# Moving the group turns of a state-space scan on VectorE, GpSimd and TensorE, and the start of a cross-attention

## The chip, the cores and the metric

The kernel runs on one core of one Trainium2 chip. The metric is the device time of one execution in microseconds. TensorE is called PE here, VectorE DVE, ScalarE ACT, GpSimd POOL and SyncE SP.

## The reference

One decoder layer over 2048 tokens of 256 numbers, in three parts, each behind a layernorm and added to its input:

```python
x = x + mamba2(layernorm(x), ...)            # 64 heads of 64, state 128, convolution over 4 tokens
x = x + cross_attention(layernorm(x), ctx)   # 16 query heads, 4 key/value heads, 64 context tokens
x = x + mixture_of_experts(layernorm(x))     # 8 experts, top 2, and 2 shared ones

# the end of mamba2, which the change is about:
g = (y + D * xs) * silu(z)                   # y from the scan; the gate
var = mean(g * g, axis=-1)                   # over all 4096 channels of a token
out = (g * rsqrt(var + EPS) * norm_w) @ W_out.T

# the start of cross_attention:
q = rmsnorm(xn @ Wq + bq); k = rmsnorm(ctx @ Wk + bk); v = ctx @ Wv + bv
out = softmax(q @ k.T * scale + mask) @ v @ Wo
```

## The kernel before

The kernel is a row of blocks, each with one instruction stream per engine; an engine takes its own stream strictly in order and waits on semaphores. Between blocks all engines wait for each other.

**The scan** (`mamba_scan`) works on 128 tiles: 4 groups of 512 tokens (`NG`), and in each group 32 tiles of 128 channels (`NCT`). Tile n is channel tile n % 32 of group n // 32. The result of a group is scaled per token by the root of the mean of squares over all 32 tiles, so at the end of a group, the turn, a chain runs over four engines:

- POOL's `product` (L607) makes gT from the gated value, ACT squares it, POOL's `add_square` (L618) adds the squares up in g_sum;
- PE's `sums` (L859) adds g_sum over the channels into ps_s;
- DVE's `add_out` reads it (`sum_mean`, L769) into r_out, POOL's `root` (L623, L625) raises it to the power -1/2, and DVE adds ps_out, times that root, to xres in four instructions (L774, `x_added`);
- PE's `out_proj` of the next group's first tile (L851) waits for `x_added`, as it writes ps_out afresh.

For one iteration n the streams are, in order:

- PE: `transposes(n)` (L827, of xs), `x_proj(n + 2)`, `z_proj(n + 1)` (L808), `out_proj(n - 1)`, `scan(n)` (L839); after the first tile of a group `sums` of the group before.
- DVE: `gate(n - 1)` (L764), `x_times_dt(n)` (L754, reads the transposes), `conv_x(n + 1)` (three taps, L723), at the first tile of a group `add_out` of the group before, then `matrices(n + 1)` (L735), `silu_x(n + 1)` (L741), `silu_z(n + 1)` (L748).
- ACT: `scale_x(n + 1)`, `gaps(n + 2)`, `tanh_x(n + 1)`, `square(n - 1)`, `tanh_z(n + 1)`, `decays(n + 2)`.
- POOL: `product(n)`, `add_square(n - 1)`; at the last tile of a group also `add_square(n)` and `root`.

In the last iteration ACT also rounds the query weights (`wq_high`, L687). After its loop DVE subtracts the rounded from the raw ones (L796, two instructions of 2048 columns) and only then does `gate(127)` and the last `add_out`. PE fills its end with `context_keys(0)` to `(3)` (L873), the keys of the cross-attention.

**The cross-attention** begins on PE with a wait for six small memsets of POOL (`consts_done`), then `values(0)` to `(2)` (L1540), `ln_T(0)` (L1401, transposes of the normalised x), eight `q_pair(0, n)` (L1419) with `values(3)` after the second, the transposes of the keys, `sum_squares(0)`, eight `value_weights(0, n)` (L1488), `scores_T` (L1459), `sum_T(0)` (L1439), `ln_T(1)`, `scores(0, 0)` (L1471). ACT copies `xT_high(0)` (L1098) behind `v_out(1)`, DVE then makes `xT_low` (L1242), for which `q_pair` waits. From `sum_T` DVE makes `q_mean` (L1260), POOL the root of 32 columns (L1073), and DVE's first softmax instruction (L1279) needs that root and the scores. Eight batches of 256 tokens follow, and after them the block of the experts.

## Time and profile before

| | us |
|---|---|
| median of 3 runs | 1741.13 (1740.04 to 1750.29) |
| the profiled execution | 1741.51 |
| its span, first to last instruction | 1739.7 |
| the scan, first to last gate | 117.6 to 977.6 |
| the block of the cross-attention starts | 987.9 |
| the experts start, about | 1305 |

In the rows below the first number is the start in us from the beginning of the span, the second the busy time of the merged instructions, then engine, line, operation, what is written from what is read, the shape and the count. In brackets: how long the engine stood idle before it, and what ended that.

### The profile page before, as it was taken

To read this page: it belongs to the slowest core of one execution; us is meant where nothing else is said; L and a number is where in the kernel's file an instruction comes from. 1 tells how busy PE (TensorE), PEld (TensorE's weight loads), DVE (VectorE), ACT (ScalarE), POOL (GpSimd) and SP (SyncE) were. 2 spreads that over 40 slices of the span, in tenths; PEclk is the share of its full clock that TensorE was granted. 3 is DMA by queue.
4 is the path that set the end of the run, shared out by engine and by line. 5 is a ranking of instruction groups with operands and counts; after the bars stand their busy time and mean duration, and the time that the engine had idled before them with its cause. 6 is when DMAs were issued, how large, how long until landed. Compare 5 with 4: busy or idle time off the path is not lost. (4 is left out here: it accounts for less than half of the span.)

```text
span 1739.7 us, 28893 instructions
## 1 busy us (share of the span) xinstructions
PE 1615.6 (93%) x9892; PEld 1292.0 (74%) x9892; DVE 1308.3 (75%) x2046; ACT 1222.3 (70%) x2531; POOL 599.8 (34%) x469
## 2 busy tenths in 40 slices
PE   5469999899998999989999889999977999999999
PEld 3357777677776777767777567778756889999888
DVE  7859999899998999989999756666666633333355
ACT  4669999799997999989999466655644423434331
POOL 1414343333433334333433421113111655333570
PEclk9689999999999999999999999999989999999999
DMA  7956444344443444434443100000104232223231
GB/s 301 392 219 241 170 152 164 127 165 164 152 170 121 170 157 159 162 130 163 155 168 146 54 1 1 1 1 1 46 1 164 79 137 89 89 91 137 76 105 45
DMA packets 74269, 220.31 MB, mean 127 GB/s; under 512 B 8849, under 2 KB 29585, under 8 KB 72465
## 3 DMA queue, kind: packets, MB, share of 16 engines
q1 hardware_dynamic: 68464, 192.38, 30.2%
q0 software_dynamic: 5664, 26.09, 4.2%
q8 instruction: 84, 1.38, 0.3%
q14 instruction: 57, 0.46, 0.1%
HBM read 184.62 MB, written 33.82 MB: 126 GB/s over the span
## 5 line engine op out<-in xcount | busy, mean ns | idle before, releaser
L607 POOL TENSOR_TENSOR m_gT<-m_gy,m_zs 128x512 f32<-128x512 f32 x128 | 165.4, 1293 | 554.0 <-DVE m_gy L764 554.0
L723 DVE SCALAR_TENSOR_TENSOR m_xc<-banks,k_cw,m_xc 128x510 f32<-128x510 f32 (+2 forms) x384 | 285.6, 744 | 20.5 <-ACT m_xc L642 11.4
L808 PE MATMUL banks<-pair_hi,m_wxz 128*128 128x512 f32 x680 | 245.0, 411 | 0.6 <-DMA m_wxz<-w_split 0.6
L851 PE MATMUL m_ps_out<-k_won,m_gT 128*128 128x256 f32 x1024 | 242.1, 379 | 2.5 <-POOL m_gT L607 2.5
L735 DVE TENSOR_TENSOR m_mat<-m_mat,k_cbm 128x768 f32<-128x768 f32 x256 | 232.6, 950 | 2.0 <-ACT m_mat L663 2.0
L851 PEld LDWEIGHTS m_ps_out<-k_won,m_gT 128*128 128x128 f32 x1024 | 193.8, 190 | 35.7 <-POOL m_gT L607 4.6
L839 PE MATMUL m_ps_y<-m_mat,m_xdt 128*64 128x256 f32 (+1 forms) x2048 | 194.7, 332 | 0.0
L663 ACT ACTIVATE m_mat<-m_mat 128x1536 f32<-128x1536 f32 x128 | 188.5, 1473 | 0.1
L839 PEld LDWEIGHTS m_ps_y<-m_mat,m_xdt 128*64 128x64 f32 x2048 | 126.8, 136 | 79.5 <-issue 42.5
L654 ACT ACTIVATE m_mat<-m_a_all,k_cum 128x256 f32<-128x256 f32 x340 | 170.7, 502 | 0.6 <-PE m_ps_y L839 0.6
L618 POOL TENSOR_TENSOR m_g_sum<-m_g_sum,m_g_sq 128x512 f32<-128x512 f32 x124 | 162.2, 1308 | 4.5 <-ACT m_g_sq L669 4.4
L808 PEld LDWEIGHTS banks<-pair_hi,m_wxz 128*128 128x128 f32 x680 | 130.0, 191 | 29.8 <-DMA m_wxz<-w_split 1.3
L2307 PE MATMUL f_gu<-f_room,f_gT_hi 128*128 x468 | 141.3, 363 | 2.4 <-issue 2.4
L2160 DVE TENSOR_TENSOR f_h<-f_silu,f_gu 128x256 f32<-128x256 f32 (+1 forms) x117 | 44.1, 377 | 129.6 <-PE f_ps_hT L2317 107.4
L808 PE MATMUL banks<-pair_lo,m_wxz 128*128 128x512 f32 x340 | 136.0, 400 | 0.0
L656 ACT ACTIVATE m_mat<-m_a_all,k_cum 128x128 f32<-128x128 f32 x340 | 134.1, 395 | 0.0
L808 PE MATMUL banks<-pair_hi,k_w_first 128*128 128x512 f32 x344 | 127.6, 411 | 6.6 <-PEq L73 6.6
L675 ACT ACTIVATE m_th<-m_xc 128x512 f32<-128x512 f32 x128 | 80.6, 630 | 41.5 <-DVE m_xc L723 27.0
L1073 POOL TENSOR_TENSOR a_q_r<-a_q_ve,a_neg_half 128x32 f32<-128x32 f32 x8 | 43.4, 5427 | 187.7 <-DVE a_q_ve L1260 187.7
L642 ACT ACTIVATE m_xc<-banks,logits,k_cw 128x512 f32<-128x512 f32 x128 | 98.3, 768 | 13.2 <-PE banks L808 13.2
L827 PE MATMUL banks<-ident,m_xs 128*128 128x128 f32 x512 | 85.9, 291 | 21.9 <-DVE m_xs L741 21.9
L764 DVE SCALAR_TENSOR_TENSOR m_gy<-m_xs,logits,m_ps_y 128x512 f32<-128x512 f32 x128 | 95.6, 747 | 11.3 <-PE m_ps_y L839 3.1
(305 smaller groups left out, 3676.7 us busy)
## 6 DMA issues: line engine op xcount, KB each, us to landing
m_wxz<-w_split SPq DMA_DIRECT2D x85, 512.0 KB, 3.2
m_a_all<-a_by_head SPq DMA_DIRECT2D x85, 512.0 KB, 4.2
k_w_first<-w_split SPq DMA_DIRECT2D x43, 512.0 KB, 3.2
k_a_first<-a_by_head SPq DMA_DIRECT2D x43, 512.0 KB, 4.2
w_split<-p_w_hl SPq DMA_DIRECT2D x16, 1024.0 KB, 9.7
raw<-in_w_gate_up POOLq DMA_DIRECT2D x9, 1280.0 KB, 6.6
raw<-in_w_xz SPq DMA_DIRECT2D x16, 512.0 KB, 7.2
raw<-in_w_down POOLq DMA_DIRECT2D x9, 640.0 KB, 7.8
```

The source lines that it names most:

```text
L607: pool.tensor_tensor(gT[:, n % 2, :], gy[:, n % 2, :], zs[:, n % 2, :], ALU.mult).then_inc(g_done, 1)
L618: pool.tensor_tensor(g_sum[:, g % 2, :], g_sum[:, g % 2, :], g_sq[:, n % 2, :], ALU.add)\
L642: act.activation(xc[:, n % 2, :], ps_x[n % 2][:, :], ACT.Identity, bias=cb[:, c:c + 1], scale=cw[:, c, TAPS - 1:TAPS]).then_inc(x_scaled, 1)
L654: act.activation(mat[:, u, h, b * TRI:b * TRI + SEQ], a_all[u][:, h, b * SEQ:(b + 1) * SEQ], ACT.Relu, bias=cum[:, t, head:head + 1], scal ...
L656: last = act.activation(mat[:, u, h, b * TRI + SEQ:(b + 1) * TRI], a_all[u][:, h, b * SEQ + P:(b + 1) * SEQ], ACT.Relu, bias=cum[:, t + 1, ...
L663: act.activation(mat[:, n % 3], mat[:, n % 3], ACT.Exp, scale=-1.0).then_inc(exp_done, 1)
L723: dve.scalar_tensor_tensor(out=out[:, :, k:], in0=ps[:, :, 0:SEQ - k], scalar=cw[:, c, TAPS - 1 - k:TAPS - k], in1=out[:, :, k:], op0=ALU. ...
L735: dve.tensor_tensor(mat[:, u, h, :], mat[:, u, h, :], cbm[:, g * BG:(g + 1) * BG, :].rearrange("p b t -> p (b t)"), ALU.mult)\
L808: last = pe.matmul(ps[:, :], w, a, start=m == 0, stop=m == len(terms) - 1)
L839: last = pe.matmul(ps_y[h * HD:(h + 1) * HD, b * SEQ + at:(b + 1) * SEQ], xdt[:, 2 * b + half, h * HD:(h + 1) * HD], mat[:, u, h, b * TRI ...
L851: last = pe.matmul(ps_out[:, q * HID:(q + 1) * HID], gT[:, n % 2, q * P:(q + 1) * P], won[:, c, :], start=c == 0 and q % 2 == 0, stop=c == ...
L2307: last = pe.matmul(ps_gu[m % 4][:, 0:2 * (i1 - i0)], a, w, start=q == 0, stop=q == len(terms) - 1)
```

## The change

- **Turns inside the scan.** `add_out` is split: the reading of ps_s becomes `mean_out`, which DVE does one tile later, behind `gate` of the new group's first tile and ahead of `x_times_dt`; the four additions follow behind the taps of that tile. POOL's `root` goes one iteration later, ahead of that iteration's `product`. In that "turned" tile PE does `scan(n)` ahead of `out_proj(n - 1)`.
- **End of the scan.** The last tile is turned on PE, too. The weight subtraction becomes four halves: one ahead of `gate(127)`, three behind it. POOL does `add_square(126)` ahead of `product(127)`. The last `sums` go ahead of `context_keys(2)`.
- **Cross-attention.** PE's wait for the memsets goes to `sum_squares(0)`; `ln_T(0)` goes ahead of `values(2)`, `xT_high(0)` ahead of `v_out(1)`; `sum_T(0)` goes behind the second `value_weights`, `q_mean(0)` behind the second `vw_high`; `ln_T(1)` goes ahead of `scores_T(0, .)`, `xT_high(1)` ahead of their copies. Waits for `wq_split` count to four in place of two.

```diff
--- before.py
+++ after.py
@@ -625,12 +625,17 @@
                 pool.tensor_tensor(r_out[:], r_out[:], neg_half[:, 0:TPG], ALU.pow).then_inc(r_done, 1)
 
             for n in range(N):
-                product(n)
+                if n % NCT == 1 and n > 1:
+                    root(n // NCT - 1)
+                if n < N - 1:
+                    product(n)
                 if n % NCT > 0:
                     add_square(n - 1)
+                if n == N - 1:
+                    product(n)
                 if n % NCT == NCT - 1:
                     add_square(n)
-                    root(n // NCT)
+            root(NG - 1)
 
         @block.scalar
         def _(act):
@@ -764,9 +769,11 @@
                 dve.scalar_tensor_tensor(out=gy[:, n % 2, :], in0=xs[:, n % 2, :], scalar=d_ch[:, c:c + 1],
                                          in1=ps_y[:, :], op0=ALU.mult, op1=ALU.add).then_inc(gy_done, 1)
 
-            def add_out(g):
+            def mean_out(g):
                 dve.wait_ge(sum_ready, g + 1)
                 dve.tensor_scalar(r_out[:], ps_s[:, 0:TPG], 1.0 / (NCT * P), None, ALU.mult).then_inc(sum_mean, 1)
+
+            def add_out(g):
                 dve.wait_ge(r_done, g + 1)
                 dve.wait_ge(out_ready, (g + 1) * NCT)
                 for q in range(TPG):
@@ -780,22 +787,32 @@
             silu_x(0)
             silu_z(0)
             for n in range(N):
+                turned = n % NCT == 1 and n > 1
                 if n >= 1:
                     gate(n - 1)
+                if turned:
+                    mean_out(n // NCT - 1)
                 x_times_dt(n)
                 if n + 1 < N:
                     conv_x(n + 1)
-                if n % NCT == 0 and n > 0:
+                if turned:
                     add_out(n // NCT - 1)
                 if n + 1 < N:
                     matrices(n + 1)
                     silu_x(n + 1)
                     silu_z(n + 1)
-            for k in range(KK):
+            def wq_low(k, half):
+                cols = slice(half * TOK // 2, (half + 1) * TOK // 2)
                 dve.wait_ge(wq_copied, k + 1)
-                dve.tensor_tensor(xT_lo[:, k, :], wq_raw[:, k, :], xT_hi[:, k, :].bitcast(F32), ALU.subtract)\
+                dve.tensor_tensor(xT_lo[:, k, cols], wq_raw[:, k, cols], xT_hi[:, k, cols].bitcast(F32), ALU.subtract)\
                     .then_inc(wq_split, 1)
+
+            wq_low(0, 0)
             gate(N - 1)
+            wq_low(0, 1)
+            wq_low(1, 0)
+            wq_low(1, 1)
+            mean_out(NG - 1)
             add_out(NG - 1)
 
         @block.tensor
@@ -885,15 +902,18 @@
                     z_proj(n + 1)
                 if n == N - 1:
                     context_keys(0)
-                if n >= 1:
+                turned = n % NCT == 1 and n > 1 or n == N - 1
+                if n >= 1 and not turned:
                     out_proj(n - 1)
                 scan(n)
+                if turned:
+                    out_proj(n - 1)
                 if n % NCT == 0 and n > 0:
                     sums(n // NCT - 1)
             context_keys(1)
             out_proj(N - 1)
+            sums(NG - 1)
             context_keys(2)
-            sums(NG - 1)
             context_keys(3)
 
 
@@ -1045,7 +1065,7 @@
             for dst, src in ((qn_row[:], qn.partition_broadcast(P)), (kn_row[:], kn.partition_broadcast(P)),
                              (mask_sb[:], mask), (wr[:].rearrange("p k e -> p (k e)"), router_w)):
                 sp.dma_start(dst, src).then_inc(rows_loaded, 16)
-            sp.wait_ge(wq_split, KK)
+            sp.wait_ge(wq_split, 2 * KK)
             sp.dma_start(raw[:, 0:NH * HID], wo).then_inc(wo_loaded, 16)
             sp.wait_ge(vw_ready, NP * HP)
             for dst, src, loaded in next_weights:
@@ -1151,8 +1171,8 @@
 
             act.wait_ge(bias_loaded, 16 * 2)
             v_out(0)
+            xT_high(0)
             v_out(1)
-            xT_high(0)
             v_out(2)
             for n in range(HP):
                 q_out(0, n)
@@ -1165,9 +1185,9 @@
             ss_copy(0)
             for n in range(HP):
                 vw_low(0, n)
+            xT_high(1)
             for i in range(NU):
                 sT_copy(0, i)
-            xT_high(1)
             def f_high(b):
                 act.wait_ge(f_T_ready, b + 1)
                 if b >= 1:
@@ -1363,7 +1383,8 @@
                                   k_r[:, p].unsqueeze(2).broadcast_to([P, NKV, D]), ALU.mult).then_inc(k_scaled, 1)
             for n in range(HP):
                 vw_high(0, n)
-            q_mean(0)
+                if n == 1:
+                    q_mean(0)
             for b in range(NB):
                 if b + 1 < NB:
                     xT_low(b + 1)
@@ -1534,7 +1555,6 @@
                         last = pe.matmul(ps_m[:, q * E:(q + 1) * E], a, w, start=m == 0, stop=m == len(terms) - 1)
                 last.then_inc(logits_ready, 1)
 
-            pe.wait_ge(consts_done, 2 + QUAD)
             def values(v):
                 for k in range(KK):
                     last = pe.matmul(ps_v[v], wv_sb[:, k, v * D:(v + 1) * D], cT[:, k, :], start=k == 0, stop=k == KK - 1)
@@ -1542,9 +1562,9 @@
 
             values(0)
             values(1)
+            ln_T(0)
             values(2)
-            ln_T(0)
-            pe.wait_ge(wq_split, KK)
+            pe.wait_ge(wq_split, 2 * KK)
             for n in range(HP):
                 q_pair(0, n)
                 if n == 1:
@@ -1556,13 +1576,15 @@
                     last = pe.transpose(ps_k[p][:, v * P:(v + 1) * P], k_tok[:, p, v * D:(v + 1) * D], ident)
                 last.then_inc(kT_ready, 1)
             pe.wait_ge(v_done, NKV)
+            pe.wait_ge(consts_done, 2 + QUAD)
             sum_squares(0)
             for n in range(HP):
                 value_weights(0, n)
+                if n == 1:
+                    sum_T(0)
+            ln_T(1)
             for i in range(NU):
                 scores_T(0, i)
-            sum_T(0)
-            ln_T(1)
             scores(0, 0)
             for b in range(NB):
                 more = b + 1 < NB
```

## Rows read from the trace of the kernel before

**Rows 1.** The page: busy us, share and instructions of each engine.
```profile
PE 1615.6 (93%) x9892; PEld 1292.0 (74%) x9892; DVE 1308.3 (75%) x2046; ACT 1222.3 (70%) x2531; POOL 599.8 (34%) x469
```

**Rows 2.** Busy time by stretch: stretch, length, engines, PEclk, DMA.
```profile
core 0: us, PE busy (x) PEld busy (x) DVE busy (x) ACT busy (x) POOL busy (x), PEclk, DMA share, GB/s
315.01:321.58 6.57, 6.57 (x41) 5.07 (x42) 6.43 (x9) 6.44 (x15) 2.54 (x2) 1.00 0.38 130
321.58:342.82 21.24, 15.51 (x89) 12.23 (x90) 14.63 (x23) 13.57 (x28) 6.38 (x6) 0.84 0.29 106
990.00:993.20 3.20, 3.20 (x5) 1.32 (x4) 2.03 (x5) 1.05 (x2) 0.06 (x1) 0.52 0.66 155
1040.80:1044.20 3.40, 3.34 (x15) 3.34 (x16) 3.33 (x4) 1.84 (x7) 0.00 (x0) 0.51 0.02 5
```

**Rows 3.** Timeline of an ordinary tile of the scan.
```profile
314.89 0.66 PE L827 MATMUL banks<-ident,m_xs 128*128 128x128 f32 x4
315.68 0.68 DVE L754 TENSOR_TENSOR m_xdt<-banks,k_dt 128x512 f32<-128x512 f32 x1
315.84 1.29 POOL L607 TENSOR_TENSOR m_gT<-m_gy,m_zs 128x512 f32<-128x512 f32 x1 [4.04 <-DVE m_gy L764]
316.28 2.30 DVE L723 SCALAR_TENSOR_TENSOR m_xc<-banks,k_cw,m_xc 128x510 f32<-128x510 f32 x3
...
318.19 1.89 PE L851 MATMUL m_ps_out<-k_won,m_gT 128*128 128x256 f32 x8
```

**Rows 4.** Timeline of the first turn.
```profile
328.04 0.97 PEld L859 LDWEIGHTS m_ps_s<-k_ones,m_g_sum 128*128 128x128 f32 x8 [0.17 <-issue]
...
329.13 0.16 DVE L769 TENSOR_SCALAR m_r_out<-m_ps_s 128x4 f32<-128x4 f32 x1 [3.98 <-PE m_ps_s L859]
...
330.77 1.66 DVE L774 SCALAR_TENSOR_TENSOR xres<-m_ps_out,m_r_out,xres 128x256 f32<-128x256 f32 x4 [1.48 <-POOL m_r_out L625]
...
334.82 1.11 PE L827 MATMUL banks<-ident,m_xs 128*128 128x128 f32 x4 [5.73 <-DVE m_xs L741]
```

**Rows 5.** Timeline of the scan's end.
```profile
970.21 1.88 PE L873 MATMUL banks<-xn_ffn 128*128 128x512 f32 x4
...
970.99 1.27 POOL L607 TENSOR_TENSOR m_gT<-m_gy,m_zs 128x512 f32<-128x512 f32 x1 [3.89 <-DVE m_gy L764]
...
971.43 6.27 DVE L796 TENSOR_TENSOR pair_lo<-raw,pair_hi 128x2048 fp32r<-128x2048 f32 x2
972.23 3.32 POOL L618 TENSOR_TENSOR m_g_sum<-m_g_sum,m_g_sq 128x512 f32<-128x512 f32 x1
...
974.25 1.52 PE L839 MATMUL m_ps_y<-m_mat,m_xdt 128*64 128x256 f32 x16
...
984.11 1.96 PE L873 MATMUL banks<-xn_ffn 128*128 128x512 f32 x4
...
985.92 1.66 DVE L774 SCALAR_TENSOR_TENSOR xres<-m_ps_out,m_r_out,xres 128x256 f32<-128x256 f32 x4 [1.47 <-POOL m_r_out L625]
```

**Rows 6.** Timeline of the cross-attention's start.
```profile
987.86 0.12 POOL L1056 MEMSET a_neg_half<- 128x32 f32 x1 [1.98 <-POOLq L533]
...
988.44 5.40 PE L1540 MATMUL a_ps_q<-xn_ffn 128*128 128x512 f32 x8 [2.37 <-POOL a_which L1060]
...
994.97 0.14 PEld L1401 LDWEIGHTS a_ps_m<-ident,a_xn 128*128 128x128 f32 x1 [0.24 <-issue]
...
997.45 0.36 PE L1419 MATMUL a_ps_q<-a_xT_hi,pair_hi 128*128 128x256 f32 x1 [1.46 <-issue]
```

**Rows 7.** Timeline from the q sums to the first softmax.
```profile
1026.99 0.44 PE L1439 MATMUL a_ps_m<-ident,a_ss 128*128 128x128 f32 x2
...
1027.73 5.43 POOL L1073 TENSOR_TENSOR a_q_r<-a_q_ve,a_neg_half 128x32 f32<-128x32 f32 x1 [20.90 <-DVE a_q_ve L1260]
...
1028.27 1.04 PE L1471 MATMUL banks<-ident,a_sT 128*128 128x128 f32 x8
...
1033.27 1.23 DVE L1279 TENSOR_TENSOR a_s<-banks,a_q_r 128x1024 f32<-128x1024 f32 x1 [3.48 <-POOL a_q_r L1073]
...
1040.86 0.58 PE L1419 MATMUL a_ps_q<-a_xT_hi,pair_hi 128*128 128x256 f32 x1 [3.69 <-ACT a_q_sq L1113]
```

## The prediction, made blind

> **What bounds the kernel now.** I read the busy shares first: PE is at work 93% of the span, no other engine over 75% [rows 1]. So the question is where PE stands, or runs at half clock. Cutting the scan at the starts of successive gates (the gate is DVE's instruction that takes ps_y) gives that. An ordinary tile lasts 6.57 us, and PE is busy for all 6.57 of it at a granted clock of 1.00 (2.4 GHz), with DVE at 6.43 and ACT at 6.44 [rows 2]. PE sets the pace there, with 0.14 us to spare on DVE. The stretch over a change of token group, from gate(31) to gate(33), lasts 21.24 us where two tiles make 13.14, and the clock is 0.84 [rows 2]. So a turn costs 8.10 us. The other two turns inside the scan repeat it.
>
> The timeline of that stretch says why. PE's sums start at 328.04; DVE reads them at 329.13 after standing 3.98 us; it stands 1.48 us more for POOL's root; the four additions start at 330.77; and PE gets its next transposes, those of tile 33, at 334.82 after 5.73 us with nothing to do [rows 4]. A chain PE, DVE, POOL, DVE, PE is walked while the other work waits in DVE's queue behind it. After a rest PE is slow: the two stretches of the cross-attention that follow rests of 2.37 and 3.69 us [rows 6, 7] show granted clocks of 0.52 and 0.51 [rows 2], that is 1.2 GHz.
>
> **Interior turns (three).** From the ordinary tile I take lags that I then lay along the new order. Transposes to the multiply by dt: 314.89 to 315.68, 0.79; gate to product on POOL, 0.83 (315.01 is the gate). That multiply to the taps: 0.60. Taps: 2.30, the next instruction starting 0.08 before their end, so 2.22. Transposes to the output projection, which comes after both projections: 3.30 [rows 3].
>
> Scan(32), and with it gate(32) and the sums at 328.04, come as before up to the sums, because DVE now goes on with the matrices and silus of tile 33 while PE runs. The sums hold PE 0.97 us, then 0.17 of issue [rows 3, 4], so the transposes of tile 33 start at 329.18 and not at 328.04. DVE does gate(32), then the mean at 329.13 as before (0.16 us), and waits for the transposes: multiply at 329.97, taps at 330.57, additions at 332.79. From the start of the additions to the next transposes the old trace takes 330.77 to 334.82, 4.05 us [rows 4], and the same instructions stand there now; so the transposes of tile 34 start at 336.84. Without a turn they would start at 328.04 + 6.57 = 334.61. The turn costs 2.23 us in place of 8.10: **5.87 each, 17.6 for three**.
>
> What is queued behind what: the root on POOL now stands behind product(32), which starts 0.83 after its gate and takes 1.29 [rows 3]; gate(32) is due at 328.16, so product ends near 330.3. The way from mean to additions took 1.64 with the root in it [rows 4], so the root is in by about 331.9, 0.9 before the additions want it. If that cover went, up to 1.64 would come back per turn. On PE the turned tile has scan(33) ahead of out_proj(32): the latter must wait until the additions have emptied ps_out, at 332.79 + 1.66 = 334.45. PE reaches it at 329.18 + 3.30 for the projections plus 1.5 for the scan, 334.2, so PE stands 0.3, and its 1.9 us end at 336.4, before the transposes of tile 34, which wait behind it. Bounds: the sums alone (1.14) give 6.96 per turn; the exposed root gives 4.2; together 12.7 to 20.9. I stay at 17.6 since every lag is a row.
>
> **End of the scan.** Before, both weight subtractions (6.27 us) lie on DVE between the last multiply and gate(127), so PE waits for product(127) and POOL's additions come late; the last additions end at 985.92 + 1.66 = 987.58 [rows 5]. Now scan(127) follows the first context keys (end 972.1) and takes 1.5; gate(127) can go at 973.6, with one half subtraction ahead of it and three behind. The other three fall just where POOL has add_square(126), product(127) and add_square(127) to do. The row of the old trace is a warning: POOL's addition at 972.23 took 3.32 where 1.29 is usual, until 1.27 after the first subtraction let go; and the second subtraction ended 2.15 after POOL had finished at 975.55 [rows 5]. So I let one wait for the other and take 1.08 for a half alone.
>
> In turn, then: first half 972.26 to 973.36 (product(126) ends at 972.26), add_square(125) to 974.6, second half to 975.7, add_square(126) to 977.0, third half to 978.05, product(127) to 979.3, fourth half to 980.4, add_square(127) to 981.65. The sums follow at 981.7, ahead of the third context keys now. From sums to the end of the additions a turn took 328.04 to 332.43, 4.39 [rows 4], which gives 986.1; the last two context keys, 1.96 each [rows 5] less their overlap, end near 986.2. **1.4 us gained** against 987.58. Bounds: 0.7 if DVE's three halves go first in one piece; 4.0 if nothing collided (sums after out_proj(127) at 979). Four halves for two instructions add less than 0.2, inside that.
>
> The Trainium skill (SBUF — State Buffer, "Who interferes with whom") says that a DVE instruction with two SBUF inputs and a POOL instruction reading SBUF exclude one another for their whole length, the later one standing still. It speaks against this part: the critical product and sum are moved among the subtractions. By it the end gains the 1.4; by sharing without waiting it would gain 4.0. The trace agrees with the rule in its one collision, the 3.32.
>
> **Start of the cross-attention.** Engines start there 0.3 after the last of the scan (987.58 to 987.86) [rows 5, 6]; PE starts at 988.44, released by the last memset of POOL, 0.56 after the first. That wait moves behind the q projections, where the memsets are long done. PE now also rests only some 0.4 at the boundary, not 2.37, so I expect the full clock: values(0) and values(1) are eight passes. At a clock of 1.00 four passes of this shape take 1.9 with their drain [rows 5], so eight take 3.5 and end near 991.4 from 987.9; ln_T(0) follows, for which xn is normalised by then in the old trace. From ln_T to the first q matmul it takes 994.97 to 997.45, 2.48, of which PE stood 1.46 [rows 6]; the 1.7 of values(2) now lie in it. q starts at 993.9 in place of 997.45: **3.5 gained** beyond the boundary. If the clock is as low as before, the eight passes take 4.8 (988.44 to 994.97, less the 1.7) and the gain is 2.2. ACT takes xT_high(0) ahead of v_out(1), which then ends near 993.9, in time for the second q pair at 995.3. Least: 1.0, if only the consts wait and part of the standing go. No DMA is issued by any moved step; SP's wait for the split is met before it is reached, and wo lands long before its use.
>
> **q sums.** POOL's root of the 32 q sums runs 1027.73 to 1033.16, and DVE's first softmax stands 3.48 for it, though the scores end at 1029.3 [rows 7]. Moved behind the second of eight value-weight pairs, it is done some 9 us earlier, under the other six. Next late are the scores. Of sum_T (0.44) and ln_T(1) (four transposes, 0.66 [rows 3]), which stood just ahead of them, ACT's copies of the transposed scores now wait as well, so they end between 1029.3 and 1029.9: softmax starts near 1029.7, 3.6 earlier. PE's rest of 3.69 at 1040.86, which is ACT behind the exponent behind that softmax [rows 7], then shrinks, and with it the 3.4 us at half clock after it [rows 2]: 1.6 more. **5.2 together**; 2.0 at least (half of the wait coming back elsewhere), 5.4 at most.
>
> **Sum.** 17.6 + 1.4 + 3.5 + 5.2 = 27.7 off the profiled execution's 1741.5 (span 1739.7 and 1.8 around it), which is the median 1741.1 for my purpose: 1713.8, say **1714**. The ends, 12.7 + 0.7 + 1.0 + 2.0 = 16.4 and 20.9 + 4.0 + 3.6 + 5.4 = 33.9, are 1725 and 1708. The rest, later batches and the experts, is a chain through PE and moves as a block.
>
> **Rivals.**
> - The clock stays low where it is low now: 17.6 + 1.4 + 2.2 + 3.6 = 24.8, 1717. For it: PE still stands some 2 us before out_proj(127). Against: the rests right ahead of the two places are 0.4 now, where the falls followed 2.37 and 3.69.
> - A turn keeps its root, because POOL takes it late behind product(32): 12.7 + 1.4 + 3.5 + 5.2 = 22.8, 1719. Against: 0.9 of cover.
> - The cross-attention gives nothing: another wait of DVE or ACT takes the place of those removed, 17.6 + 1.4 = 19.0, 1722.5. For it: ACT is the next releaser in rows 7.
> - The change doesn't do what it says: the turn still walks its chain, since the mean ahead of the multiply holds DVE as before: 1735 to 1741. Against: only 0.2 of that wait is left by the sums' row.
> - Slower: without rests at the turns the granted clock sinks in the scan itself, which is PE bound over some 880 us: 1% of clock costs 8.8, so below 0.969 all is eaten, and below 0.949 the kernel is over 1% slower (at 0.94, 52.8 lost and 27.7 gained: 1767). Against: thirty tiles without a rest end in a stretch at 1.00 [rows 2].
>
> **How the numbers follow.** Forecast 0.52 (1710 to 1716), low clock 0.16, late root 0.10, no gain in the cross-attention 0.10, not as it says 0.08, slower 0.04. A difference under 1% (17.4 us, so 1723.7) is about what a measurement of this kernel cannot tell from none: faster 0.83 (a little of the third rival lies beyond), same 0.13, slower 0.04. Range 1708 to 1723, the unknown costs in it.
>
> **What would show it.** Gate(31) to gate(33) near 15.4 us at a clock of 1.00 in all three turns; DVE's mean right behind gate(32), its additions right behind taps; a POOL addition or product of over 2 us near the last gate; the first q matmul about 6.0 us after the block's first memset, not 9.6; softmax released by the scores and not by POOL. I am wrong if PE shows a wait of over 1 us at the turns, or if the time from the first softmax to the end of the cross-attention grows.

## The result, and the profile after

The changed kernel takes **1715.84 us** (median of 10 runs, 1713.85 to 1720.71) against 1741.65 for the kernel before (10 runs, 1739.84 to 1750.29): a ratio of 0.9844, interval 0.9825 to 0.9863, so 1.6% faster. The forecast was 1714. The profiled execution of the new kernel lasted 1712.74 us with a span of 1711.0, 28.7 less than the 1739.7 of before; the mean granted clock rose from 0.974 to 0.981. Executions of one and the same kernel differ by up to 0.6% here, by how often TensorE's clock falls after a rest (before lies near 1741 in some runs and near 1749 in others), so the parts below are read stretch by stretch.

The busy line of the page after stands against [rows 1]: PE's busy time is 8.3 us less with the same 9892 instructions, because fewer of them run at half clock, and its share is 94%.

```profile
PE 1607.3 (94%) x9892; PEld 1285.2 (75%) x9892; DVE 1311.5 (77%) x2048; ACT 1221.7 (71%) x2531; POOL 602.3 (35%) x469
```

The busy time by stretch answers to [rows 2] (stretch, its length, busy time of PE, PEld, DVE, ACT and POOL, granted clock, DMA share, GB/s). The ordinary tile is unchanged. The stretch from gate(31) to gate(33) has fallen from 21.24 to 15.56 us, and its clock is 1.00 where it was 0.84; the second turn's is the same to 0.01.

```profile
315.43:322.00 6.57, 6.57 (x41) 5.06 (x42) 6.43 (x10) 6.44 (x15) 2.54 (x2) 1.00 0.39 123
322.00:337.56 15.56, 14.73 (x93) 11.30 (x93) 15.42 (x24) 14.29 (x31) 6.69 (x6) 1.00 0.46 166
534.40:549.96 15.56, 14.74 (x93) 11.30 (x93) 15.41 (x24) 14.30 (x31) 6.68 (x6) 1.00 0.40 152
...
968.38:972.00 3.62, 3.62 (x9) 1.66 (x10) 3.58 (x10) 1.04 (x2) 1.38 (x8) 1.00 0.20 38
```

The timeline of the first turn after the change answers to [rows 4] (start, length, engine, line; in brackets the idle time ahead and what ended it).

```profile
326.82 1.62 POOL L618 TENSOR_TENSOR m_g_sum<-m_g_sum,m_g_sq 128x512 f32<-128x512 f32 x1 [1.45 <-ACT m_g_sq L674]
...
327.21 1.78 DVE L746 SCALAR_TENSOR_TENSOR m_xs<-m_th,m_xc 128x512 f32<-128x512 f32 x1
...
328.49 1.05 PE L876 MATMUL m_ps_s<-k_ones,m_g_sum 128*128 128x1 f32 x8
...
329.41 0.64 PE L844 MATMUL banks<-ident,m_xs 128*128 128x128 f32 x4
329.51 0.73 DVE L769 SCALAR_TENSOR_TENSOR m_gy<-m_xs,logits,m_ps_y 128x512 f32<-128x512 f32 x1
...
330.17 0.15 DVE L774 TENSOR_SCALAR m_r_out<-m_ps_s 128x4 f32<-128x4 f32 x1
...
330.84 2.30 DVE L728 SCALAR_TENSOR_TENSOR m_xc<-banks,k_cw,m_xc 128x510 f32<-128x510 f32 x3
...
331.91 1.03 POOL L625 TENSOR_TENSOR m_r_out<-m_r_out,logits 128x4 f32<-128x4 f32 x1
...
333.05 1.65 DVE L781 SCALAR_TENSOR_TENSOR xres<-m_ps_out,m_r_out,xres 128x256 f32<-128x256 f32 x4
...
334.85 1.97 PE L868 MATMUL m_ps_out<-k_won,m_gT 128*128 128x256 f32 x8 [0.55 <-DVE xres L781]
...
337.10 0.66 PE L844 MATMUL banks<-ident,m_xs 128*128 128x128 f32 x4 [0.28 <-DVE m_xs L746]
```

Read the brackets first: the waits of 3.98, 1.48 and 5.73 us of [rows 4] are gone, and 0.55 and 0.28 stand on PE in their place. DVE never waits: mean, taps and additions follow one another.

The end of the scan, against [rows 5]:

```profile
953.75 1.92 DVE L807 TENSOR_TENSOR pair_lo<-raw,pair_hi 128x1024 fp32r<-128x1024 f32 x1
...
954.54 4.46 POOL L618 TENSOR_TENSOR m_g_sum<-m_g_sum,m_g_sq 128x512 f32<-128x512 f32 x2
...
955.90 0.75 DVE L769 SCALAR_TENSOR_TENSOR m_gy<-m_xs,logits,m_ps_y 128x512 f32<-128x512 f32 x1 [0.23 <-PE m_ps_y L856]
956.57 5.72 DVE L807 TENSOR_TENSOR pair_lo<-raw,pair_hi 128x1024 fp32r<-128x1024 f32 x3
...
958.97 2.24 POOL L607 TENSOR_TENSOR m_gT<-m_gy,m_zs 128x512 f32<-128x512 f32 x1
...
961.95 1.46 POOL L618 TENSOR_TENSOR m_g_sum<-m_g_sum,m_g_sq 128x512 f32<-128x512 f32 x1 [0.74 <-ACT m_g_sq L674]
...
963.47 1.05 PE L876 MATMUL m_ps_s<-k_ones,m_g_sum 128*128 128x1 f32 x8 [0.21 <-POOL m_g_sum L618]
964.38 3.68 PE L890 MATMUL banks<-xn_ffn 128*128 128x512 f32 x8
...
966.19 1.66 DVE L781 SCALAR_TENSOR_TENSOR xres<-m_ps_out,m_r_out,xres 128x256 f32<-128x256 f32 x4 [1.47 <-POOL m_r_out L625]
```

The last product takes 2.24 us where 1.29 is usual, as the forecast had asked for. The last additions end at 967.85, the last context keys at 968.06.

The start of the cross-attention, against [rows 6], and the q sums, against [rows 7], in one timeline:

```profile
968.34 0.12 POOL L1076 MEMSET a_neg_half<- 128x32 f32 x1 [2.19 <-POOLq L533]
...
968.38 3.67 PE L1560 MATMUL a_ps_q<-xn_ffn 128*128 128x512 f32 x8 [0.32 <-PEq L533]
...
971.89 0.60 PE L1422 MATMUL a_ps_m<-ident,a_xn 128*128 128x128 f32 x4
...
973.95 0.38 PE L1440 MATMUL a_ps_q<-a_xT_hi,pair_hi 128*128 128x256 f32 x1
...
994.88 5.43 POOL L1093 TENSOR_TENSOR a_q_r<-a_q_ve,a_neg_half 128x32 f32<-128x32 f32 x1 [11.55 <-DVE a_q_ve L1280]
...
1004.72 1.09 PE L1492 MATMUL banks<-ident,a_sT 128*128 128x128 f32 x8 [0.70 <-ACT a_sT L1140]
...
1005.85 1.23 DVE L1299 TENSOR_TENSOR a_s<-banks,a_q_r 128x1024 f32<-128x1024 f32 x1 [4.02 <-PE banks L1492]
...
1013.45 0.38 PE L1440 MATMUL a_ps_q<-a_xT_hi,pair_hi 128*128 128x256 f32 x1 [0.55 <-ACT a_q_sq L1133]
```

Eight passes of values take 3.67 us in place of 5.40, after a rest of 0.32 in place of 2.37. POOL's root is done at 1000.31, and softmax is released by the scores (L1492). PE's rest behind it is 0.55 in place of 3.69.

All stretches together (us, from the starts of the instructions named; "memset" is the first of the cross-attention, "softmax" DVE's instruction that takes the scores):

| stretch | before | after | gained |
|---|---|---|---|
| start to gate(31) | 321.58 | 322.00 | -0.42 |
| gate(31) to gate(63), gate(63) to gate(95), gate(95) to gate(126) | 218.44, 218.44, 211.71 | 212.40, 212.41, 205.68 | 18.10 |
| gate(126) to the end of the last additions | 17.41 | 15.36 | 2.05 |
| from there to memset | 0.28 | 0.49 | -0.21 |
| memset to first q matmul | 9.59 | 5.61 | 3.98 |
| first q matmul to first softmax | 35.82 | 31.90 | 3.92 |
| first to third softmax | 33.62 | 32.13 | 1.49 |
| third to last softmax | 228.78 | 228.80 | -0.02 |
| last softmax to the end | 444.03 | 444.22 | -0.19 |

### The profile page after: what moved, and what is told of

Its sections match the earlier page's. It is cut to its first block and busy times, and to the rows that moved or that the text cites. A ratio compares the mean times of both kernels' runs of the same rounds, so it can differ in the third digit from the quotient of the medians.

```text
span 1711.0 us, 28895 instructions
## 1 busy us (share of the span) xinstructions
PE 1607.3 (94%) x9892; PEld 1285.2 (75%) x9892; DVE 1311.5 (77%) x2048; ACT 1221.7 (71%) x2531; POOL 602.3 (35%) x469
## 5 line engine op out<-in xcount | busy, mean ns | idle before, releaser
L2252 PE MATMUL f_gu<-f_xT_hi,f_room 128*128 128x512 f32 x320 | 101.9, 392 | 2.2 <-DVE f_xT_lo L1985 2.2
L1935 ACT ACTIVATE f_silu<-f_gu 128x256 f32<-128x256 f32 (+1 forms) x117 | 40.7, 348 | 88.1 <-PE f_gu L2329 88.1
```

The costliest lines, as they stand in the source:

```text
L2252: last = pe.matmul(bank[n % 2][:, :], w, a, start=m == 0, stop=m == len(terms) - 1)
```

## Experiments

The theory was the forecast's: four gains that add up, since all of the kernel is one chain through PE. The rivals were that the gain is mostly a matter of the clock, that one part carries it or that a part gives nothing, and that the single edits inside the turn do not matter.

The table gives, for each kernel, the profiled execution's stretches (the first turn is gate(31) to gate(63)), its span, and the median of the runs.

| kernel | first turn | gate(126) to additions' end | memset to q | q to softmax | first to third softmax | last softmax to end | span | measured |
|---|---|---|---|---|---|---|---|---|
| before, as a control, 1st | 219.82 | 19.08 | 9.59 | 35.89 | 34.61 | 446.18 | 1746.6 | 1748.36 |
| before, as a control, 2nd | 219.71 | 19.10 | 9.56 | 35.90 | 34.60 | 446.11 | 1749.0 | 1750.79 |
| turns alone | 212.40 | 17.40 | 9.59 | 35.82 | 33.64 | 444.24 | 1722.9 | 1728.0 |
| end of scan alone | 219.82 | 15.36 | 7.89 | 35.82 | 33.68 | 444.22 | 1738.9 | 1741.67 |
| start of cross-attention alone | 219.49 | 19.10 | 5.61 | 35.83 | 34.85 | 447.87 | 1746.5 | 1748.18 |
| q sums alone | 219.34 | 19.07 | 9.51 | 31.85 | 32.17 | 444.63 | 1737.8 | 1740.76 |
| changed kernel again | 212.40 | 15.37 | 5.61 | 31.89 | 32.17 | 446.22 | 1713.8 | 1714.7 |
| PE's order undone | 213.50 | 15.36 | 5.60 | 31.90 | 32.12 | 448.03 | 1721.7 | 1723.47 |
| additions ahead of taps | 214.56 | 15.36 | 5.60 | 31.98 | 32.16 | 447.94 | 1720.5 | 1722.27 |
| root ahead of product | 212.40 | 15.36 | 5.60 | 31.89 | 32.17 | 449.85 | 1716.4 | 1718.15 |
| weights not split | 212.41 | 13.39 | 5.61 | 31.97 | 32.20 | 444.75 | 1710.8 | 1712.5 |
| turn reordered further | 212.17 | 15.37 | 5.60 | 32.03 | 32.17 | 449.89 | 1718.0 | 1713.88 |

**The four parts, one at a time.** They ran on one chip, with the kernel before at 1748.66 (26 runs, 1740.24 to 1752.78).

The turns alone: root, mean, additions and PE's order, in the tiles that follow a change of group.

```diff
+                if n % NCT == 1 and n > 1:
+                    root(n // NCT - 1)
                 product(n)
...
+                if turned:
+                    mean_out(n // NCT - 1)
                 x_times_dt(n)
...
+                if turned:
+                    out_proj(n - 1)
```

> Only the three turns inside the scan are changed; the end of the scan and the cross-attention are as before. Theory (the parts add up, each by its own wait): each turn falls from 8.10 to 2.06 us beyond two ordinary tiles, as in the trace of the change, so the profile is 18.1 us shorter, about 1723, with the granted clock at 1.00 in the turns; the end of the scan, the first q matmul 9.6 us after the block's first memset, and the half clock at the values stay. Rival (the parts feed each other, the turns gained by the other parts too): clearly less than 18.

Measured: 1728.0 (1724.62 to 1732.91), ratio 0.9902, interval 0.9868 to 0.9936. The turn is 212.40, the same as in the whole change, so it owes nothing to the other three parts. The profiled execution's span is 16.8 us shorter than that of before, where 18.1 was expected: 1.2 is lost ahead of gate(31), where nothing is changed.

The end of the scan alone: scan(127) ahead of out_proj(126), the weights split in halves around gate(127), add_square(126) ahead of product(127), sums ahead of the third context keys.

```diff
+            wq_low(0, 0)
             gate(N - 1)
+            wq_low(0, 1)
+            wq_low(1, 0)
+            wq_low(1, 1)
...
             out_proj(N - 1)
+            sums(NG - 1)
             context_keys(2)
-            sums(NG - 1)
```

> Only the end of the scan is changed (gate ahead of three halves of the weight split, scan ahead of the projection in the last tile, square addition ahead of the last product, sums ahead of the third context keys). Theory: the last additions end 2.0 us earlier and the next block starts 1.8 earlier. PE's rest at the boundary falls from 2.37 us to about 0.9, as the wait for the memsets is still there; if rests of that length are what lowers the clock, the values run at full clock and another 1.3 us is gained, 3.1 in all (1738.4). Rival: the clock at the values has nothing to do with that rest, then 1.8 (1739.7).

Measured: 1741.67 (1740.07 to 1744.89), ratio 0.9967, interval 0.9948 to 0.9986. Its end is the changed kernel's, 15.36. The 1738.4 expected did not come: the turns, which this edit leaves alone, are longer than in the profile of before (219.82 and 218.44). It also shows what the clock alone is worth at the next stage. The wait for the memsets is still there, but PE rests less ahead of it, and the values run at full clock:

```profile
989.10 3.70 PE L1551 MATMUL a_ps_q<-xn_ffn 128*128 128x512 f32 x8 [0.86 <-POOL a_which L1071]
```

Against 5.40 after a rest of 2.37 in [rows 6] that is 1.70, and memset to q falls by just this, from 9.59 to 7.89.

The start of the cross-attention alone.

```diff
-            pe.wait_ge(consts_done, 2 + QUAD)
...
             values(1)
+            ln_T(0)
             values(2)
-            ln_T(0)
```

> Only the start of the cross-attention is changed (no wait for the memsets ahead of the values, layernorm transposes ahead of the third values, their copy ahead of the second value copy). PE's rest at the boundary is 1.85 us, between the 0.32 of the change and the 2.37 of before. Theory: the order gives 2.5 us whatever the clock does; if the clock holds through the rest, 4.0 as in the change (1737.5), if it falls, 2.5 (1739). Rival (the 4.0 us of the change came with the earlier end of the scan, not from the order): less than 1.

Measured: 1748.18 (1739.69 to 1749.27), ratio 1.0001, interval 0.9981 to 1.002. **The time expected did not come, though the stretch did**: memset to q is 5.61, 3.98 less. PE rests 1.83 us, and the clock holds:

```profile
993.70 3.67 PE L1539 MATMUL a_ps_q<-xn_ffn 128*128 128x512 f32 x8 [1.83 <-PEq L533]
```

Against the first control, which has nearly its span, the 3.98 are given back in stretches whose code the edit leaves alone: 0.87 ahead of the first gate, 1.20 from there to gate(126), 0.24 from the first to the third softmax, 1.69 behind the last softmax. Whether the edit has a part in that is open.

The q sums alone: `sum_T(0)` and `q_mean(0)` early, and with them `ln_T(1)` and `xT_high(1)` ahead of the scores and their copies.

```diff
             for n in range(HP):
                 vw_high(0, n)
-            q_mean(0)
+                if n == 1:
+                    q_mean(0)
```

> Only the q sums of the first batch are moved, with what follows them. Theory: the first softmax starts 3.9 us earlier, released by the scores, and PE's rest of 3.69 us with the half clock after it goes, 1.5 more at the second batch's softmax, 5.4 in all (1736.1). Rival (the clock there stays low, or the gain is eaten by a later wait): 3.9 or less.

Measured: 1740.76 (1738.1 to 1743.34), ratio 0.9968, interval 0.9948 to 0.9987. q to softmax is 31.85 and the next stretch 32.17, 3.97 and 1.45 less than in the profile of before, 5.42 together, as expected (5.4). The time of 1736.1 did not come: this execution's turn and end of the scan are the longer ones (219.34 and 19.07).

**The kernel before, unchanged, as a control.**

> The kernel before, unchanged, profiled once more. Its executions lie near 1741 or near 1749, and the start of the cross-attention alone, whose stretch gave 4.0 us, did not shorten the median. Theory: an execution near 1749 is one in which the clock falls after more of PE's rests (turns of 8.9 to 9.5 us in place of 8.1, the end of the scan 19.1 in place of 17.4, the experts 447.9 in place of 444.0), and the kernel before shows the same longer stretches when it takes that long. Rival: the edit of the cross-attention's start itself made them longer; then this profile shows 8.1, 17.4 and 444.0 whatever its length.

Measured: 1748.36, beside 1750.48 for its companion. The longer stretches are there without any edit (turn 219.82, end 19.08, second softmax 34.61, experts 446.18), though not the 447.87 of the cross-attention run. The end of the scan shows the clock's part in it on one group of instructions. Behind rests of one length the eight passes of out_proj(127) take 1.99 us in the profile of before and 3.64 in this one, the same kernel:

```profile
979.75 1.99 PE L851 MATMUL m_ps_out<-k_won,m_gT 128*128 128x256 f32 x8 [2.07 <-POOL m_gT L607]
```

```profile
981.78 3.64 PE L851 MATMUL m_ps_out<-k_won,m_gT 128*128 128x256 f32 x8 [2.06 <-POOL m_gT L607]
```

That is the 1.67 between an end of 17.41 and one of 19.08. The last stretch, which no kernel here changes, lies between 444.03 and 449.89 in the table. Its first 60 us show most of it. In the profile after the change, and in that of the kernel with the root ahead of the product:

```profile
1266.78:1326.78 60.00, 48.60 (x228) 38.99 (x229) 43.70 (x83) 26.66 (x48) 7.57 (x18) 0.93 0.34 119
```

```profile
1266.55:1326.55 60.00, 49.84 (x207) 39.44 (x208) 39.18 (x71) 24.82 (x44) 7.29 (x17) 0.84 0.34 119
```

The code is the same, the clock 0.93 and 0.84 (more of the 60 us at 1.2 GHz in the second), and DVE has got through 83 instructions in the one and 71 in the other; its 80th comes 4.06 us later, of 5.63 in all. So a part of a few us is judged by its own stretch, and the time of a single execution only within some 9 us (those of the changed kernel lie between 1711.59 and 1720.71).

**Inside the turn: PE's order undone** (out_proj ahead of the scan again, in the interior turns).

```diff
-                turned = n % NCT == 1 and n > 1 or n == N - 1
+                turned = n == N - 1
```

> The change, but in the three turns PE does the output projection ahead of the scan again, as in every other tile. Theory: the projection waits for the additions (334.7 in the trace of the change) with the scan queued behind it, so PE stands some 2 us and the next transposes come 1.2 later: the 32 tiles with a turn take 213.6 in place of 212.4, and 3.6 us are lost in all, more if the clock falls. Rival (DVE alone sets the turn, PE's order is free): 212.4.

Measured: 1723.47. The first turn costs 1.10 more; the second and the third 2.73 each. The timeline shows out_proj(32) and out_proj(64) waiting for the additions:

```profile
335.26 1.97 PE L868 MATMUL m_ps_out<-k_won,m_gT 128*128 128x256 f32 x8 [1.99 <-DVE xres L781]
...
548.77 2.89 PE L868 MATMUL m_ps_out<-k_won,m_gT 128*128 128x256 f32 x8 [2.00 <-DVE xres L781]
```

and the two stretches differ in the clock:

```profile
322.42:338.73 16.31, 14.32 (x89) 10.96 (x90) 15.49 (x24) 13.58 (x28) 6.68 (x6) 1.00 0.44 158
535.92:552.80 16.88, 14.88 (x80) 11.12 (x82) 15.49 (x23) 13.58 (x28) 6.69 (x6) 0.91 0.38 142
```

So the scan in front hides some 1.4 us of PE's wait (1.99 to 0.55), and the clock, which fell in two of the three turns here, is 1.00 in all three with it.

**Additions ahead of the taps.**

```diff
                 x_times_dt(n)
+                if turned:
+                    add_out(n // NCT - 1)
                 if n + 1 < N:
                     conv_x(n + 1)
-                if turned:
-                    add_out(n // NCT - 1)
```

> The change, but the four additions stand ahead of the taps of the turned tile, right behind the multiply. Theory: DVE stands for POOL's root, which now lies behind product(32), some 2.1 us, and everything behind comes that much later: 214.5 to 214.8 for 32 tiles, 6.3 to 7.2 us lost in all. Rival (the root is not waited for, what counted was only to let gate and multiply go first): 212.4.

Measured: 1722.27. Every turn costs 2.16 more (214.56).

```profile
332.24 1.66 DVE L781 SCALAR_TENSOR_TENSOR xres<-m_ps_out,m_r_out,xres 128x256 f32<-128x256 f32 x4 [2.07 <-POOL m_r_out L625]
333.81 2.31 DVE L728 SCALAR_TENSOR_TENSOR m_xc<-banks,k_cw,m_xc 128x510 f32<-128x510 f32 x3
...
338.51 0.66 PE L844 MATMUL banks<-ident,m_xs 128*128 128x128 f32 x4 [2.50 <-DVE m_xs L746]
```

From gate(31), at 321.26 here, the additions start after 10.98 us, hardly earlier than in the changed kernel (333.05 less 322.00, 11.05): DVE stands 2.07 for the root, and everything behind stands with it.

**The root ahead of the product again**, with the rest of the change kept.

```diff
-                if n % NCT == 1 and n > 1:
+                if n % NCT == 0 and n > 0:
                     root(n // NCT - 1)
```

> The change, but POOL's root stands ahead of product(32) again, the first product of the new group. Theory: DVE wants the root only behind the taps and nobody wants product(32) before the additions are done, so either order is hidden: 212.4 for 32 tiles, no loss. Rival (the product kept waiting by the root delays PE's projection or ACT's square): 213 or more.

Measured: 1718.15, turn 212.40. The root's place alone moves nothing:

```profile
330.48 1.03 POOL L625 TENSOR_TENSOR m_r_out<-m_r_out,logits 128x4 f32<-128x4 f32 x1
...
332.80 1.65 DVE L781 SCALAR_TENSOR_TENSOR xres<-m_ps_out,m_r_out,xres 128x256 f32<-128x256 f32 x4
```

It is in at 331.51, 1.29 before the additions, which start 11.06 after gate(31) as ever; product(32) comes 1.41 later in the tile without harm, as scan(33) stands ahead of its projection.

**The changed kernel again**, together with the three kernels that follow (before beside them: 1746.19, 9 runs, 1740.46 to 1751.12).

> The change, unchanged, beside the next kernel and timed with it. Theory: the same stretches as in its first profile (212.4 for 32 tiles with a turn, 15.4 from the last but one gate to the last additions, 5.6 to the first q matmul), a ratio of 0.984 to before.

Measured: 1714.7 (1711.59 to 1715.54), ratio 0.9811, interval 0.9784 to 0.9839. The stretches are as expected (212.40, 15.37, 5.61); the ratio is lower than 0.984, as the kernel before lies at 1746.19 here and at 1741.65 beside the first ten runs.

**The weights not split**, to price the collisions at the end.

```diff
-                cols = slice(half * TOK // 2, (half + 1) * TOK // 2)
+                cols = slice(half * TOK // 2, (half + 1) * TOK // 2 if k + half == 0 else half * TOK // 2 + 8)
```

> The change, with the three halves of the weight subtraction behind the last gate cut to 8 columns each; so most of the low part of the query weights is left out. Theory (a subtraction and a POOL instruction exclude one another): product(127) and the square additions take 1.3 each, the last addition ends 2.0 us earlier, and the last but one gate to the end of the additions takes 13.4 in place of 15.4. Rival (they share, and POOL's 4.46 and 2.24 have another reason): 15.4.

Measured: 1712.5; the end takes 13.39 us, 1.97 less than 15.36.

```profile
957.87 0.42 DVE L807 TENSOR_TENSOR pair_lo<-raw,pair_hi 128x8 fp32r<-128x8 f32 x3
...
959.48 1.27 POOL L607 TENSOR_TENSOR m_gT<-m_gy,m_zs 128x512 f32<-128x512 f32 x1
...
961.48 1.26 POOL L618 TENSOR_TENSOR m_g_sum<-m_g_sum,m_g_sq 128x512 f32<-128x512 f32 x1 [0.74 <-ACT m_g_sq L674]
```

With nothing beside them on DVE, the product is back at 1.27 and the sum at 1.26 (2.24 and 1.46 in the changed kernel).

**The turn reordered further**: PE's sums behind the transposes, the mean behind the multiply, z's silu ahead of x's where the turn's POOL addition falls.

```diff
                 x_times_dt(n)
+                if turned:
+                    mean_out(n // NCT - 1)
...
                 transposes(n)
+                if n % NCT == 1 and n > 1:
+                    sums(n // NCT - 1)
```

> The change, with three more moves at the inner turns: the z silu ahead of the x silu in the new group's first tile (so that it doesn't meet POOL's last square addition), PE's sums behind the transposes of the next tile, and DVE's mean behind the multiply. Theory: the x silu takes 0.7 and not 1.8, the addition 1.3 and not 1.6, and the turn costs 1.6 to 1.8 us in place of 2.06: 212.0 for 32 tiles, 1 us in all, too little for the times to tell. Rival (the meeting of the two was not what made them long): 1.8 and 1.6 stay.

Measured: 1713.88 (1712.32 to 1719.75), ratio 0.9812, interval 0.9783 to 0.984. A turn gains 0.23 (212.17), which the time can't tell from none. PE no longer waits for the additions, but stands 0.52 for x's silu ahead of the transposes. Of the two lengths expected neither came: x's silu still meets POOL's addition (1.12, not 0.7), and the addition stays at 1.62. It ends 1.15 us behind DVE's matrices here, and 1.14 behind them in the changed kernel (327.30 and 328.44), so it was the matrices, not the silu, that it stood for:

```profile
327.31 1.81 DVE L740 TENSOR_TENSOR m_mat<-m_mat,k_cbm 128x768 f32<-128x768 f32 x2
...
328.65 1.62 POOL L618 TENSOR_TENSOR m_g_sum<-m_g_sum,m_g_sq 128x512 f32<-128x512 f32 x1 [1.46 <-ACT m_g_sq L674]
...
329.70 1.12 DVE L746 SCALAR_TENSOR_TENSOR m_xs<-m_th,m_xc 128x512 f32<-128x512 f32 x1
...
336.60 1.99 PE L872 MATMUL m_ps_out<-k_won,m_gT 128*128 128x256 f32 x8
```

**The kernel before once more**, together with these.

> The kernel before, a third profile, for the other of its two lengths. Theory: as said for its second profile; stretches without a rest of PE (31 tiles of 6.57 us; the later batches of the cross-attention) are equal in all three.

Measured: 1750.79; its stretches are the first control's within 0.11 where the table has both, so it too is a long one, where the shorter length was looked for. Over the three profiles of this kernel, gate(33) to gate(63) takes 197.19 or 197.20 and the third to the last softmax 228.65 to 228.78, equal as expected; gate(0) to gate(31) is not (203.97, 204.54, 206.20).

## Why the prediction was right, and where it missed

**Interior turns.** 5.87 each was forecast; 6.04 came, 18.1 for three (17.6). The start of tile 34's transposes was forecast at 336.84; counted from gate(31), which is 0.42 later in this execution, it came at 336.68. The turns alone gave the same stretch, so the mechanism is shown: DVE's waits go, because mean and additions stand behind work that is due anyway. The rival that the gain is mostly the clock falls by the trace of before: from the transposes of tile 33 to those of tile 34 PE worked without a rest, for 7.89 us at a clock of 0.82, where an ordinary tile takes 6.57.

```profile
334.82:342.71 7.89, 7.89 (x41) 6.20 (x41) 6.92 (x10) 3.67 (x5) 1.28 (x1) 0.82 0.26 89
```

So some 1.3 of the turn's 8.10 were the slow clock, and the other 6.8 PE's rest and the sums.

**One step missed: the cover of the root.** Gate(32) was forecast at 328.16 and came at 329.09 on the same count, since x's silu of tile 33 took 1.78 us in place of 0.69: it met POOL's extra addition of the group's last tile, 326.82 to 328.44. So product(32) and the root came late, and of the 0.9 us that the root was to be early, 0.11 was left (in at 332.94, wanted at 333.05). Nothing was lost, as the forecast had DVE wait for the transposes there: the multiply came at 329.82, for 329.97. PE's wait for the additions is 0.55, not 0.3; the forecast's own terms for it, 329.18 + 3.30 + 1.5, make 333.98 and not 334.2, and so a wait of 0.47. The rival of the late root was near, and the run with the root first shows the safer place at the same time.

**End of the scan.** 1.4 was forecast and 1.84 gained (2.05 at the additions; then PE's last context keys end last, as forecast, and the start of the next block takes 0.21 of it). From gate(126) the forecast has product(127) end after 9.13, the last sum of squares after 11.48, the additions after 15.93; the trace has 8.72, 10.92 and 15.36. The alternation of halves and POOL's instructions is as laid out, and the chain is 0.4 to 0.6 shorter. The Trainium skill (SBUF — State Buffer, "Who interferes with whom") has DVE instructions with two SBUF inputs and POOL instructions that read SBUF exclude each other. The trace agrees: without the halves the end is 1.97 us shorter, and taken one by one the instructions end in turn, each by nearly its own length (1.08 and 1.27) behind the other engine's. POOL's first addition ends at 956.80, DVE's second half at 957.88, the next addition at 959.00, the third half at 960.09, the product at 961.21, the fourth half at 962.29: 1.08 or 1.09 for a half, 1.12 for POOL. Had each gone on at half speed, DVE's ends would lie some 2.2 us apart and POOL's some 2.5 (twice 1.27); both lie 2.20 or 2.21 apart. By sharing without waiting the forecast would have been 4.0, and that end of the range is refused. Against the two controls of the kernel before, whose out_proj(127) runs slowly, the end is 3.7 shorter and not 2.05; in each profile with the changed end it takes 15.36 or 15.37 (13.39 without the halves).

**Start of the cross-attention.** 3.5 was forecast and 3.98 came, more than the 3.6 that the upper end of the range has for it: 1.73 for the clock at the values (5.40 to 3.67), 0.54 for the memsets' wait (values start 0.04 after the first memset, not 0.58), the other 1.71 from values(2) standing in the wait for xT. The undersized term is the time from ln_T to q: I took 2.48, from the weight load at 994.97 [rows 6]; the matmuls behind that load start at 995.39, and from them it is 2.06, before and after. The rival with the low clock (2.2) falls: the clock is 1.00. As a time this part alone stayed unproved (1.0001); as a stretch it is the same within 0.01 in all eight profiles that have it.

**q sums.** 3.6 and 1.6 were forecast, 3.92 and 1.49 came, 5.41 where 5.4 was the most. Softmax is released by the scores, which end 31.86 after the first q matmul before [rows 6, 7] and after; I had allowed them up to 0.6 more for ACT's copies behind sum_T and ln_T, and they needed none. POOL's root is in 5.5 us early.

**Sum.** 27.7 was forecast and 28.7 is the difference of the two spans, with 0.42 lost ahead of the first turn, in code that no edit touches. The median of 1715.84 is 1.8 above the forecast. The profiled execution is faster than all ten runs of the new kernel, while before's lies at its median, so 25.8 is what the medians show, and 31.5 in the later set (1746.19 less 1714.7). Each part's stretch alone is what it is in the whole, within 0.05; as times, the parts alone give 20.7, 7.0, 0.5 and 7.9 against 1748.66, 36.0 together. So the parts add up as stretches, not as times. One gain comes with either of two parts: the full clock at the values, 1.7 us, is there with the end of the scan alone and with the start of the cross-attention alone, and counts once in the whole.

**Rivals.** The sinking clock did not come: the turns run at 1.00 and the mean clock is higher. The two rivals by which the turns do nothing or the cross-attention gives nothing fall by the stretches.

## What to carry to other kernels

Where a chain walks from PE over DVE and POOL back to PE, put each reading instruction behind work that is due anyway, and then undo the moves one at a time: here the additions behind the taps (2.16 us a turn) and the scan ahead of the waiting projection (1.1 to 2.7) matter, and the root's place does not. Count a rest of TensorE with the stretch behind it: 1.7 us of the gain at the cross-attention came with a shorter rest ahead of a wait that was still there. Judge an edit of a few us by its stretch as long as the untouched stretches of the same kernel vary by more, and don't call a shorter stretch a shorter time before the medians show it: the start of the cross-attention gave 3.98 us in the one and a ratio of 1.0001 in the other.

## What the runs showed of the hardware that was not expected

A DVE instruction that the forecast didn't move, x's silu, went from 0.69 to 1.78 us beside POOL's last square addition of the group, ending 0.55 behind it (328.44 and 328.99). With z's silu (one input from PSUM, 0.69 beside the same addition) put ahead it was 1.12, again ending 0.55 behind it (330.27 and 330.82).

The clock after rests of nearly one length went both ways, so the forecast's "after a rest PE is slow" is no rule by length alone. After 1.99 us ahead of out_proj it stayed at 1.00 in one turn, and after 2.00 the same eight passes took 2.89 in place of 1.97 in the next, with a clock of 0.91 over the stretch, so mostly 2.4 GHz and partly 1.2. The unchanged kernel did both behind 2.06 and 2.07 ahead of out_proj(127), 1.99 or 3.64 us. With the additions ahead of the taps, rests of 2.49 to 2.50 ahead of the transposes were followed by 1.00 in all three turns; the first:

```profile
338.50:345.00 6.50, 6.49 (x40) 5.07 (x40) 6.43 (x10) 6.50 (x14) 1.86 (x2) 1.00 0.33 115
```

Rests of 0.32, 0.86 and 1.83 ahead of the values were followed by no fall; that of 2.37 was, in all five profiles that have it (5.32 to 5.40 us for the eight passes).
